# A perceiver block with its attention loop over pairs of chunks, and the context rounded on VectorE

### Which function is being tuned?

```python
def _L0_xattn_ref(query, key, value, Wq, bq, Wk, bk, Wv, bv, Wo, bo):
    q = _split_heads(query @ Wq.T + bq)      # 128 queries, 16 heads of 16
    k = _split_heads(key @ Wk.T + bk)        # 12544 context rows of 256
    v = _split_heads(value @ Wv.T + bv)
    energy = jnp.einsum('bhqd,bhkd->bhqk', q, k) / jnp.sqrt(jnp.asarray(HEAD_DIM, q.dtype))
    attn = jax.nn.softmax(energy, axis=-1)
    x = jnp.einsum('bhqk,bhkd->bhqd', attn, v)
    x = x.transpose(0, 2, 1, 3).reshape(query.shape[0], -1, D_MODEL)
    return x @ Wo.T + bo

x = x + _L0_xattn_ref(_layernorm(x, axis=-1), ctx_1024, ctx_1024, ...)
x = x + _L0_attn_ref(_layernorm(x, axis=-1), ...)   # state-space mixer, inner size 512
x = x + _L0_ffn_ref(_layernorm(x, axis=-1), ...)    # butterfly stages with W_exp and W_con, 1024 hidden
```

### What was edited?

The loop goes over pairs of chunks (a, b) with one single chunk at the end. TensorE's step for a pair is: scores 0 and 1 of a, V of a, scores 2 and 3 of a, V of b, scores 0 and 1 of b, K of a+2, scores 2 and 3 of b, K of b+2, and then all sums of a and of b. For that the exponentials of even chunks go to four more buffers, which lie in the room of the mixer's weights `b_w` and `c_w`; these two are loaded at the end of the loop. The high part of the context is made by VectorE instead of ScalarE, by a copy ahead of the low part. V of a chunk is projected in its own pair, and not two chunks ahead. At the beginning the low part of `wk`, the first V and the load of `w_exp` change places.

```diff
+        probs += [w[:, 2 * i:2 * i + 2, :].rearrange("p e n -> p (e n)").rearrange("p (h q) -> p h q", q=NQ)
+                  for w in (b_w, c_w) for i in range(2)]
...
+        def over_pairs(eng, step, single, looped=lambda: None):
+
+            step(peeled(0), peeled(1))
+            with eng.Fori(0, (NCH - 7) // 2) as n:
+                step(Chunk(2 * n + 2, 0, n + 2), Chunk(2 * n + 3, 1, n + 2))
             looped()
-            for c in range(NCH - 4, NCH):
-                step(peeled(c))
+            for c in (NCH - 5, NCH - 3):
+                step(peeled(c), peeled(c + 1))
+            single(peeled(LAST))
...
# TensorE
-            def step(k):
-                if k.number != 0:
-                    for i in (0, 1):
-                        pe.wait_ge(exped, 4 * k.c + i - 1)
-                        score(k, i)
-                if k.has(2):
-                    project_k(k.later(2))
-                for i in (2, 3):
-                    pe.wait_ge(exped, 4 * k.c + i - 1)
-                    score(k, i)
-                if k.has(2):
-                    project_v(k.later(2))
-                pe.wait_ge(v_ready, k.c + 1)
-                for i in range(4):
-                    pe.wait_ge(exped, 4 * k.c + i + 1)
-                    weigh(k, i, begin=(k.number == 0 and i == 0))
+            def sums_of(k):
+                pe.wait_ge(v_ready, k.c + 1)
+                for i in range(4):
+                    pe.wait_ge(exped, 4 * k.c + i + 1)
+                    weigh(k, i, begin=(k.number == 0 and i == 0))
+
+            def step(a, b):
+                if a.number != 0:
+                    scores_of(a, (0, 1))
+                    project_v(a)
+                scores_of(a, (2, 3))
+                project_v(b)
+                scores_of(b, (0, 1))
+                if a.has(2):
+                    project_k(a.later(2))
+                scores_of(b, (2, 3))
+                if b.has(2):
+                    project_k(b.later(2))
+                sums_of(a)
+                sums_of(b)
...
# ScalarE
-                if k.has(4):
-                    high_context(k.later(4))
...
+            def step(a, b):
+                weights_of(a, range(4))
+                weights_of(b, (0, 1))
+                if a.has(2):
+                    k_high(a.later(2))
+                weights_of(b, (2, 3))
+                if b.has(2):
+                    k_high(b.later(2))
...
# VectorE
-            def step(k):
-
-                if k.has(1):
-                    v_out(k.later(1))
-                if k.has(3):
-                    lower_context(k.later(3))
-                if k.has(2):
-                    k_low(k.later(2))
+            def split_context(k):
+                dve.wait_ge(raw_in[k.par], 16 * k.nth)
+                dve.wait_ge(k_done, k.c - 1)
+                dve.wait_ge(v_done, k.c - 1)
+                high_context(k.par).then_inc(split_hi, 1)
+                lower_context(k)
+
+            def step(a, b):
+                for k in (a, b):
+                    if k.number != 0:
+                        v_out(k)
+                    if k.has(2):
+                        split_context(k.later(2))
+                for k in (a, b):
+                    if k.has(2):
+                        k_low(k.later(2))
```

More of the change, by code:

```diff
@@ L164, in perceiver_block @@
         v_ps = pb("v_ps", [P, CT, D])
-        mixer_w_in = sem("mixer_w_in")
+        mixer_w_in, bc_w_in = sem("mixer_w_in"), sem("bc_w_in")
         x_in, ident_in, wq_in, wk_in, wv_in, wo_in, mixer_in, ffn_in = (sem(n) for n in (
@@ L283, in peeled, with probs_of @@
             return Chunk(c, c % 2, c // 2 + 1, c)
[L285 to L290, removed]
+        def probs_of(k, i):
+            return probs[i] if k.par or k.number == LAST else probs[4 + i]
+        def over_pairs(eng, step, single, looped=lambda: None):
+            step(peeled(0), peeled(1))
+            with eng.Fori(0, (NCH - 7) // 2) as n:
+                step(Chunk(2 * n + 2, 0, n + 2), Chunk(2 * n + 3, 1, n + 2))
             looped()
-            for c in range(NCH - 4, NCH):
-                step(peeled(c))
+            for c in (NCH - 5, NCH - 3):
+                step(peeled(c), peeled(c + 1))
+            single(peeled(LAST))
         def wait_from(eng, s, value, k, first):
@@ L361, in _ @@
             sp.wait_ge(rows_ready, 1)
-            sp.wait_ge(scored, 4)
+            sp.wait_ge(scored, 8)
             load_shift(shift_in)
-            for i in range(2):
-                sp.dma_start(up_y[i][:, :], A["w_exp"][i]).then_inc(up_in, 16)
             def load_late():
@@ L375, in load_late @@
                     sp.dma_start(to[:, :], A[name]).then_inc(mixer_in, 16)
-                for to, name in ((dt_w, "dt_w"), (b_w, "b_w"), (c_w, "c_w"), (out_w, "out_w")):
+                for to, name in ((dt_w, "dt_w"), (out_w, "out_w")):
                     sp.dma_start(to[:, :, :], A[name]).then_inc(mixer_w_in, 16)
@@ L381, in load_late @@
                 sp.dma_start(out_bias[:, 1, :], row_on_all("down_bias")).then_inc(ffn_in, 16)
-            def step(k):
-                if k.has(4):
-                    load_context(k.later(4))
-                if k.has(2):
[L387 to L391, removed]
+                sp.wait_ge(weighed, 4 * LAST - 4)
+                for to, name in ((b_w, "b_w"), (c_w, "c_w")):
+                    sp.dma_start(to[:, :, :], A[name]).then_inc(bc_w_in, 16)
+            def step(a, b):
+                for k in (a, b):
+                    if k.has(4):
+                        load_context(k.later(4))
+                for k in (a, b):
+                    if k.has(2):
+                        stack_k(k.later(2))
+                if a.number == 0:
+                    for i in range(2):
+                        sp.dma_start(up_y[i][:, :], A["w_exp"][i]).then_inc(up_in, 16)
+            over_pairs(sp, step, lambda k: load_late())
             def general():
@@ L475, in score, with times_probs @@
                 times_q(k.par, i).then_inc(scored, 1)
-            def times_probs(par, i, begin=False):
+            def times_probs(par, i, p, begin=False):
                 t, g = i // 2, i % 2
@@ L482, in times_probs @@
                     last = pe.matmul(acc[32 * (h % 4):32 * (h % 4) + VW, 2 * g + h // 4, :],
-                                     v_sb[par][:, t, 8 * g + h, :], probs[i][:, h, :],
+                                     v_sb[par][:, t, 8 * g + h, :], p[:, h, :],
                                      start=(begin and h < 4), stop=False, skip_group_check=True)
@@ L487, in weigh @@
             def weigh(k, i, begin=False):
-                times_probs(k.par, i, begin).then_inc(weighed, 1)
+                times_probs(k.par, i, probs_of(k, i), begin).then_inc(weighed, 1)
             def turn_maxima():
@@ L563, in _ @@
             project_k(peeled(1))
-            pe.wait_ge(wv_split, 1)
-            project_v(peeled(0))
             pe.wait_ge(q_stacked, 16 * (STACK - 1) * Q_PARTS)
@@ L569, in _ @@
                 score(peeled(0), i)
-            project_v(peeled(1))
+            pe.wait_ge(wv_split, 1)
+            project_v(peeled(0))
             pe.wait_ge(max_read, 1)
@@ L575, in _, with scores_of @@
             pe.matmul(acc[:, 1, 0:1], one_row[:, :], top_all[:, :], start=True, stop=True).then_inc(top_spread, 1)
-            def step(k):
-                if k.number != 0:
-                    for i in (0, 1):
-                        pe.wait_ge(exped, 4 * k.c + i - 1)
-                        score(k, i)
-                if k.has(2):
-                    project_k(k.later(2))
-                for i in (2, 3):
+            def scores_of(k, two):
+                for i in two:
                     pe.wait_ge(exped, 4 * k.c + i - 1)
                     score(k, i)
-                if k.has(2):
-                    project_v(k.later(2))
+            def sums_of(k):
                 pe.wait_ge(v_ready, k.c + 1)
@@ L592, in step, with single @@
                     weigh(k, i, begin=(k.number == 0 and i == 0))
-                if k.number == 0:
-                    pe.wait_ge(shift_in, 16 * Q_PARTS)
+            def step(a, b):
[12 more added lines that the diff above has]
+                sums_of(b)
+                if a.number == 0:
+                    pe.wait_ge(shift_in, 16 * Q_PARTS)
+            def single(k):
+                scores_of(k, (0, 1))
+                project_v(k)
+                scores_of(k, (2, 3))
+                sums_of(k)
             hinted = []
-            over_chunks(pe, step, lambda: hinted.append(pe.mark_branch_hint_location()))
+            over_pairs(pe, step, single, lambda: hinted.append(pe.mark_branch_hint_location()))
             keep_warm(4, k_ps[0][:, :, :].rearrange("p g n -> p (g n)"))
@@ L628, in general @@
                         pe.wait_ge(g_exped, 4 * n + (i + 1))
-                        times_probs(0, i).then_inc(g_weighed, 1)
+                        times_probs(0, i, probs[i]).then_inc(g_weighed, 1)
```

(58 more changed lines are left out.)

### What does the profiler show before the change?

The page is one execution under the profiler, slowest core; times in us unless marked ns, Lnnn a source line. Parts: engine busy times, 40 slices in busy tenths (PEclk is TensorE's granted clock), DMA queues, the critical chain, the costliest instruction groups (busy, mean ns, idle before and its releaser), DMA issues.

```text
span 405.1 us, 13563 instructions
## 1 busy us (share of the span) xinstructions
PE 384.2 (95%) x5368; PEld 358.1 (88%) x5368; DVE 206.5 (51%) x297; ACT 273.9 (68%) x391; POOL 336.5 (83%) x246
## 2 busy tenths in 40 slices
PE   7596999999999999999999999999999999798987
PEld 6585999999999999999999999999999999676966
DVE  6631664356644745754643357447434833126773
ACT  4255686868686868686868686868686867553651
POOL 5015999999999999999999999999999999898010
PEclk9988999999999999999999999999999999989999
DMA  6729567496576566857555656495565572992000
GB/s 181 240 84 320 163 242 269 162 357 233 181 233 204 206 180 229 288 171 249 212 202 207 193 222 259 155 299 220 198 213 194 224 254 110 283 376 76 0 2 13
DMA packets 36191, 82.06 MB, mean 203 GB/s; under 512 B 5392, under 2 KB 6816, under 8 KB 33104
## 3 DMA queue, kind: packets, MB, share of 16 engines
q1 hardware_dynamic: 32464, 59.10, 41.5%
q0 software_dynamic: 3424, 22.24, 17.0%
q10 hardware_dynamic: 288, 0.52, 0.4%
HBM read 42.78 MB, written 0.13 MB: 106 GB/s over the span
## 4 chain that ended last, share of the span: by engine, by line
PE 84%; DVE 6%; DMA 5%; ACT 2%; issue 2%; SPq 1%; DVEq 0%; ACTq 0%
PE scores L467 25%; PE acc L482 22%; PE k_ps L436 16%; PE v_ps L453 16%; DMA k_stack<-k_lo 3%; DMA raw<-ctx_dram 1%; PE acc L534 1%; DVE probs L1075 1%; PE k_ps L706 1%; PE scores L700 1%; DVE top L965 1%; ACT probs L733 1%; PE k_ps L690 0%; SPq L257 0%; PE scores L545 0%
## 5 line engine op out<-in xcount | busy, mean ns | idle before, releaser
L733 ACT ACTIVATE probs<-scores 128x1024 f32<-128x1024 f32 x192 | 186.4, 1027 | 80.8 <-PE scores L467 80.8
L467 PE MATMUL scores<-q_stack,k_stack 128*128 128x256 f32 x784 | 118.1, 293 | 8.8 <-ACT probs L733 5.3
L467 PEld LDWEIGHTS scores<-q_stack,k_stack 128*128 128x128 f32 x784 | 102.2, 191 | 19.8 <-issue 13.1
L881 DVE TENSOR_TENSOR c_lo<-raw,c_hi 128x512 fp32r<-128x512 f32 x49 | 97.7, 1995 | 5.0 <-ACT c_hi L728 5.0
L1237 POOL TENSOR_TENSOR prod<-down_y,stage_w 128x1024 f32<-128x1024 f32 x40 | 97.1, 2449 | 2.8 <-DMA stage_w<-down_w_dram 1.8
L1237 POOL TENSOR_TENSOR prod<-up_y,stage_w 128x1024 f32<-128x1024 f32 x40 | 97.5, 2464 | 0.9
L482 PE MATMUL acc<-probs,v_sb 128*32 128x128 f32 x3136 | 96.6, 276 | 0.0
L482 PEld LDWEIGHTS acc<-probs,v_sb 128*32 128x32 f32 x3136 | 83.3, 110 | 6.6 <-issue 0.4
L899 DVE TENSOR_TENSOR v_sb<-v_ps,bv 128x512 f32<-128x512 f32 x49 | 33.8, 691 | 102.2 <-PE acc L482 102.2
L887 DVE SCALAR_TENSOR_TENSOR k_lo<-k_ps,bk,k_hi 128x256 fp32r<-128x256 f32 x98 | 42.8, 478 | 56.5 <-ACT k_hi L716 56.4
L1242 POOL TENSOR_TENSOR up_y<-prod 128x512 f32<-128x512 f32 x40 | 54.3, 1379 | 1.6
(11 more groups left out here) (159 smaller groups left out, 306.8 us busy)
## 6 DMA issues: line engine op xcount, KB each, us to landing
k_stack<-k_hi SPq DMA_DIRECT2D x96, 256.0 KB, 2.5
raw<-ctx_dram SPq DMA_DIRECT2D x49, 256.0 KB, 2.8
k_stack<-k_lo SPq DMA_DIRECT2D x49, 256.0 KB, 2.5
stage_w<-up_w_dram POOLq DMA_DIRECT2D x10, 1024.0 KB, 6.1
stage_w<-down_w_dram POOLq DMA_DIRECT2D x10, 1024.0 KB, 5.9
up_y<-w_exp_dram SPq DMA_DIRECT2D x2, 512.0 KB, 4.2
down_y<-w_con_dram POOLq DMA_DIRECT2D x2, 512.0 KB, 5.8
in_w<-in_w_dram SPq DMA_DIRECT2D x1, 1024.0 KB, 6.9
```

What stands on the lines that cost most here:

```text
L467: last = pe.matmul(scores[i % 2][:, j * 2 * NQ:(j + 1) * 2 * NQ], k_stack[par][:, j, g, t * TK:(t + 1) * TK], q_stack[:, :, j, g, :], star ...
L733: return act.activation(to, ps, ACT.Exp, scale=DH ** -0.5)
L881: return dve.tensor_tensor(c_lo[par][:, :, :], raw[par][:, :, :], c_hi[par][:, :, :], ALU.subtract)
```

### What were the times without the change?

| | |
|---|---|
| time, median of 3 runs | 404.64 us (403.39 to 405.15) |
| the profiled execution: its own time, its span | 406.86 us, 405.1 us |
| busy: PE, DVE, ACT, POOL | 384.2, 206.5, 273.9, 336.5 us |
| granted TensorE clock, mean | 0.987 |
| exponential, 128x1024 (ACT, x192), mean | 1027 ns |
| high part of K, 128x256 (ACT, x98), mean | 472 ns |
| high part of the context (ACT, x49), mean | 644 ns |
| bias addition of V (DVE, x49), mean | 691 ns |
| low part of K (DVE, x98), mean | 478 ns |
| GpSimd's sums of a butterfly stage (x80), mean | 1372 ns |

### What did the forecast say?

The prediction took TensorE to bound the chunk loop: fewer sums save 10 us, but VectorE's late splits add +3 us per pair, about +70 us; it predicted 472 us, between 422 and 500, with chance 0.82 of slower by over 0.5%.

### What happened to the run time?

Change in run time: +18.0%.

The changed kernel takes 477.23 us (median of 4 runs, 476.52 to 478.39), beside 404.89 us for the kernel before on the same chip (median of 4 runs, 403.39 to 408.96): a ratio of 1.1796, 95% interval 1.1762 to 1.1831. The profiled spans are 475.4 us and 405.1 us, 70.3 us apart.

The account below looks back on a forecast made before the run.

Parts of the forecast that it names:

- TensorE bounds the loop, and one group of sums per pair saves about 0.4 us per pair, 10 us in all: TensorE's chunk loop: one group of weighed sums per pair instead of two takes 0.4 us off each pair's 13.66 us.
- GpSimd holds up the copy like the difference, and slips in between the two: 4.2 us per chunk: VectorE's context split beside GpSimd: copy 0.42, wait 1.3, difference 0.69, GpSimd instruction in between 1.8, together 4.2 us per chunk.
- twice the difference's rate: VectorE's high-part copy runs at twice the rate of the low-part difference, yet was expected to be held up alike.
- The second split ends too late for K of b+2; +3 us per pair: Within a pair, the second split ends at 12.4 us and TensorE's K waits; +3 us per pair, about +70 us.
- The full chain that the prediction wrote down: One pair: second split ends at 12.4 us, K takes 1.4, sums with changes 3.8: 17.6 us instead of 13.66.
- The price is VectorE's copy: VectorE also makes the rounded context, and can begin chunk a+2 only after V of a, in the pair needing both splits.
- If copy and difference seldom wait, the kernel ends near 396 us: Strongest other side: second split ends at 8 us, TensorE hardly waits, kernel near 396 us; chance of over 0.5% faster 0.14.
- GpSimd's butterflies might become the last: Exception to the 396 us case: GpSimd's butterflies, which end at 373 us, might become the last to finish.

### Why was the prediction right in its main step, and where it missed?

The main cause: VectorE's split of the next context chunk into a high part (the copy) and a low part (the difference) is held up by GpSimd's long instructions, and the new order can begin that split only behind V of the pair and asks for it within the same pair. The new kernel takes 477.2 us against 404.9 us. With GpSimd's butterfly instructions cut to 32 of 1024 columns it took 422.4 us, and TensorE's idle time in front of K for VectorE's difference fell from 50.6 us to 0.7 us. The same cut in the old kernel gave 1.4 us (404.6 to 403.2 us). So about 53 of the 72 us need both, the changed kernel and GpSimd's work.

- *TensorE bounds the loop, and one group of sums per pair saves about 0.4 us per pair, 10 us in all.* The direction was right, the size was not. The prediction took one chunk of 6.83 us twice; over the loop two chunks took 13.6 us. With GpSimd short, most of the new pairs took 13.48 to 13.53 us, a saving of some 0.1 us per pair or 3 us in all. Part of the 0.4 us went to a short stop ahead of V of b: the eight score matmuls there occupy 1.15 us (214.10 to 215.25) instead of 0.96 to 1.02 us, as the second half of them wants an exponential that ends at 214.46 us.
- *GpSimd holds up the copy like the difference, and slips in between the two: 4.2 us per chunk.* Right as a mechanism, and somewhat too large. In the middle of the loop, copy and difference took 2.18 + 1.65 us for one chunk and 0.91 + 2.75 us for the other, 3.8 and 3.7 us with their starts; from 45 to 362 us, beside GpSimd's stages, the means of 38 chunks were 1.56 + 2.05 = 3.6 us, and over the whole kernel 1.39 + 1.82 = 3.2 us. The prediction's "twice the difference's rate" for the copy is 0.42 against 0.69 us as whole durations. VectorE's instructions with one operand in PSUM were not held up: the bias addition of V took 0.69 us with GpSimd busy and with it short. The Trainium skill ("SBUF — State Buffer", section "Who interferes with whom") says that a VectorE operation in a 2-port mode, or one with two SBUF inputs beside a GpSimd instruction that reads SBUF, contends with GpSimd by an exclusive lock: whoever issues first holds it for the whole instruction. The hold-ups agree with it. The order does not always: with the copy back on ScalarE, one difference of 5.52 us begins at 226.33 us in the trace, while GpSimd issues a DMA (225.97 to 226.56 us), and ends only when two GpSimd products in a row, begun at 226.59 us, have both ended.
- *The second split ends too late for K of b+2; +3 us per pair.* Right in the path, and near in size partly by luck. The pair took 16.74 us, 3.1 us more than two chunks before, with 1.09 us of waiting ahead of K of a+2 and 1.59 us ahead of K of b+2. The full chain that the prediction wrote down, 17.6 us, was too long by 0.9 us, nearly all from the two splits of 4.2 us that took 3.8 and 3.7 us. The prediction then took +3 instead of +4 us because some splits would not meet GpSimd. That is not what happened: 15 pairs in a row all took 16.65 to 16.81 us, which is also the time of two rounds of GpSimd's products and sums. No run tells apart whether VectorE's chain or this common rhythm sets the 3.1 us.
- *The price is VectorE's copy.* This step of the prediction put too much on the copy. With the copy back on ScalarE and the new order kept, the kernel took 470.8 us: the difference alone was now held up for 2.48 us on average instead of 1.82 us. And the old kernel with VectorE's copy alone took 410.7 us, with 2.1 us of waiting for the split. By the prediction's own terms, two splits of 2.0 us without the copy would have ended at 8 us, in time; but a mean of 2.0 us taken from the old order hid single differences of up to 5.6 us, and in the new order with ScalarE's copy TensorE waited 19 times for a late one, up to 2.8 us each. Which engine copies matters little, as the copy added some 6 us in either order. In the old order the split had about a chunk's time to spare, and the last chunk began no later with VectorE's copy than without it. Projecting V ahead again while keeping the pairs was not tried, so the place of V and the pairing are not told apart.
- *If copy and difference seldom wait, the kernel ends near 396 us.* Wrong in size: with GpSimd's instructions cut, where the copy took 0.42 us and the difference 0.69 us, the kernel took 422.4 us. The prediction's sum had nothing for the edges of the loop. There the new kernel waits 13.7 us for the K parts that a DMA stacks (3.4 us before), 8.9 us of it in one place where the loop begins, and stands idle for 6.5 us behind the branch on a flag that follows the loop (0.6 us before). Net of what became shorter, 2.8 us of the loss lie ahead of the paired loop and 7.2 us behind it. The prediction of 472 us came as near as it did also by luck: 23 pairs of +3 us put 69 us on the loop (404.6 + 69 would be 473.6 us), and the loop became only 60.3 us longer, as its last pairs run beside a GpSimd that is nearly done and take 13.5 and 13.3 us. The missing 10 us at the edges stand against these 9 us.
- *GpSimd's butterflies might become the last.* They did not; they ended at 384.4 us (367.2 us in the old kernel), and the loop at 423 us.

What is open: the cause of the 6.5 us behind the branch. Marking the branch hint one pair later changed nothing (477.6 us). The loads of the mixer's weights, which the old kernel issued 11 us ahead of this place and the new one 3 us ahead of it, are a candidate that no run tests.

### What carries over to other kernels?

Before an operation is put on VectorE, or its deadline is drawn nearer, look whether GpSimd runs long instructions beside it, and take the duration of the nearest like operation in that stretch, not the one alone: 0.69 us here was 1.8 to 2.5 us on average, and over 5 us in single cases. Then ask how long ahead of its use the result is made; with about a chunk of slack such hold-ups cost nothing in the loop and some 6 us in the whole kernel, most of it behind the loop, and with no slack some 50 us. A change of order is best tried alone first, with the neighbour engine made quiet in one run, as that tells how much the order costs by itself and how much needs the contention.

### What did the runs show of the hardware that was not expected?

- Removing one of two contended operations made the other slower: the difference went from 1.82 us to 2.48 us on average when the copy ahead of it went to ScalarE, and TensorE's wait for it fell only from 50.6 to 38.7 us.
- Pair and GpSimd fell into step. In the changed kernel 15 pairs in a row, counted between the starts of their sums from 107.81 to 358.47 us, took 16.65 to 16.81 us. In the same stretch GpSimd did two rounds of two products and two sums from the `prod` at 212.14 us to that at 228.87 us, 16.73 us.
- At the loop's entry TensorE waited once for 8.9 us for the DMA that stacks K (35.1 to 44.0 us). From 36 to 44 us the DMA engines were 99% busy, with the 1 MB of the first butterfly weights issued at 34.07 us and `w_exp`, another 1 MB, at 38.03 us; that these two loads made it late is not shown, as no run moved them. Before this stop the granted clock was at its upper level (1.00 from 30 to 36 us), and behind it at the lower one (0.50 from 44 to 49 us): two matmuls of V took 0.63 us instead of 0.40 us.
- Small instructions are held up too: with VectorE's copy in the old order, an operation on two operands of 128x1 elements took 2.20 us instead of 0.16 us beside a GpSimd product.
- The longest hold-ups follow a DMA issue on GpSimd. In the old kernel, in the one with VectorE's copy alone and in the new order with ScalarE's copy, 19 copies or differences of the context took over 5 us. 18 of them begin while GpSimd issues the load of a stage's weights (0.59 us), right ahead of two products in a row, and end only behind both products. The other begins 0.3 us after the first product.
